# First attention: row maxima taken over two units of 1024 columns, exponent scores in a ring of two banks

## What was changed

The maxima scores get four banks in place of three, as two units of two banks: both heads of a step lie in one unit, and one reduction of 1024 columns takes their four maxima per partition in place of two reductions of 512. TensorE waits for a free unit once per step. The exponent scores get two banks (4 and 5) in place of three, and ScalarE still takes the exponent head by head. ScalarE's wait before it reads the query projection is written in another form.

```diff
--- before.py
+++ after.py
@@ -37,7 +37,7 @@
 
 
     NT, SLOTS = 6, 8
-    RING = 3
+    RING, EXP_BANK = 2, 4
     NSTACK = 5
 
 
@@ -510,9 +510,7 @@
                                ACT.Abs, accum_out=wsum[:, w:w + 1]).then_inc(S["w1_abs"], 1)
 
             def evac_q(b):
-                act.wait_ge(S["q_ps"], b + 1)
-                if b <= APART:
-                    act.wait_ge(S["k_ps"], b + 1)
+                act.wait_ge(S["k_ps" if b <= APART else "q_ps"], b + 1)
                 if b:
                     act.wait_ge(S["rest_ready"], b)
                 act.activation(nat[:, 0:F], PS[:, 7, 0:F], ACT.Identity, bias=bq[:, 0:1]).then_inc(S["nat_ready"], 1)
@@ -537,7 +535,7 @@
                 for e in range(2):
                     n = 2 * pairs + e
                     act.wait_ge(S["t_ps"], n + 1)
-                    act.activation(prob[:, u % 4, 2 * F * e:2 * F * (e + 1)], PS[:, RING + n % RING, :],
+                    act.activation(prob[:, u % 4, 2 * F * e:2 * F * (e + 1)], PS[:, EXP_BANK + n % RING, :],
                                    ACT.Exp, scale=SCALE0).then_inc(S["prob_ready"], 1)
 
             def evac_maxima(b):
@@ -743,18 +741,19 @@
                     dve.wait_ge(S["q_ps"], b - 1)
                 normalise(0, b, xn[:, b % 2, :]).then_inc(S["xn_ready"], 1)
 
-            def row_max(b, k):
-
-                n = 16 * b + k
-                dve.wait_ge(S["s_ps"], n + 1)
-                if k == 0 and b:
+            def row_max(b, pr):
+
+                n = NP * b + pr
+                dve.wait_ge(S["s_ps"], 2 * n + 2)
+                if pr == 0 and b:
                     dve.wait_ge(S["m_parts"], 2 * b)
-                pr, e = k // 2, k % 2
-                dve.tensor_reduce(m32[:, :, e, pr], PS[:, n % RING, :].rearrange("p (w s) -> p w s", w=2),
+                bank = 2 * (n % RING)
+                dve.tensor_reduce(m32[:, :, :, pr].rearrange("p w e -> p e w"),
+                                  PS[:, bank:bank + 2, :].rearrange("p e (w s) -> p e w s", w=2),
                                   AX.X, ALU.max, negate=True).then_inc(S["s_max"], 1)
 
             def split_maxima(b):
-                dve.wait_ge(S["s_max"], 16 * (b + 1))
+                dve.wait_ge(S["s_max"], NP * (b + 1))
                 if b:
                     dve.wait_ge(S["m_ps"], b)
                 dve.tensor_copy(mparts[:, :, 0, :, :], m32[:, :, :, :]).then_inc(S["m_parts"], 1)
@@ -831,8 +830,8 @@
                 if i + 1 < NB:
                     norm_x(i + 1)
                 for k in range(16):
-                    if 2 <= i < NB + 2:
-                        row_max(i - 2, k)
+                    if 2 <= i < NB + 2 and k % 2 == 0:
+                        row_max(i - 2, k // 2)
                     if i >= 5 and k == (1 if i == LAST else RECIP_AT):
                         recip_sums(i - 5)
                     if i == 8 and k == 8:
@@ -1090,15 +1089,15 @@
                 mm.then_inc(S["v_ps"], 1)
 
             def scores_for_max(b, k):
-                n = 16 * b + k
+                pr, e = k // 2, k % 2
+                n = NP * b + pr
                 if k == 0:
                     pe.wait_ge(stacked(b), stacked_count(b))
-                if n >= RING:
+                if n >= RING and e == 0:
                     pe.wait_ge(S["s_max"], n - RING + 1)
-                pr, e = k // 2, k % 2
                 z, head = b % NSTACK, slice(64 * e, 64 * e + 64)
                 for tt in range(2):
-                    mm = pe.matmul(PS[:, n % RING, tt * F:(tt + 1) * F], qst[head, z, pr, tt * P:(tt + 1) * P],
+                    mm = pe.matmul(PS[:, 2 * (n % RING) + e, tt * F:(tt + 1) * F], qst[head, z, pr, tt * P:(tt + 1) * P],
                                    kst[head, z, pr, :], start=True, stop=True)
                 mm.then_inc(S["s_ps"], 1)
 
@@ -1127,7 +1126,7 @@
                     pe.wait_ge(S["prob_ready"], n - RING + 1)
                 z, pr, head = b % NSTACK, pair(u), slice(64 * e, 64 * e + 64)
                 for st in range(2):
-                    mm = pe.matmul(PS[:, RING + n % RING, st * F:(st + 1) * F],
+                    mm = pe.matmul(PS[:, EXP_BANK + n % RING, st * F:(st + 1) * F],
                                    kst[head, z, pr, st * P:(st + 1) * P], qst[head, z, pr, :],
                                    start=True, stop=True)
                 mm.then_inc(S["t_ps"], 1)
@@ -1209,7 +1208,7 @@
                 pe.wait_ge(S["a_bf"], b + 1)
                 if b == 0:
                     pe.wait_ge(S["w1_done"], 3)
-                    pe.wait_ge(S["s_max"], 16 * NB)
+                    pe.wait_ge(S["s_max"], NP * NB)
                 if b == 1:
                     pe.wait_ge(S["prob_ready"], 2 * NP * NB)
                 if b >= 2:
```

## What the kernel has to compute

```python
def _L0_xattn_ref(target, source, target_mask, source_mask, Wq, bq, Wk, bk, Wv, bv):
    ...
    dot = jnp.einsum('bhdt,bhds->bhts', q, k) / math.sqrt(HEAD_DIM)
    mask = target_mask[:, :, :, None] * source_mask[:, :, None, :]
    dot = mask * dot - (1.0 - mask) * NEG
    amap = jax.nn.softmax(dot, axis=-1) * mask
    out = jnp.einsum('bhts,bhds->bhdt', amap, v)
    return out.reshape(b, HEADS * HEAD_DIM, t)

x = x + jnp.tanh(g_xattn[0]) * _L0_xattn_ref(_layernorm(x, axis=-1), ctx_2048, mask, mask, Wq, bq, Wk, bk, Wv, bv)
x = x + jnp.tanh(g_ffn[0]) * _L0_ffn_ref(_layernorm(x, axis=-1), ...)
x = x + jnp.tanh(g_xattn[1]) * _L1_xattn_ref(_layernorm(x, axis=-1), ctx_2048, ctx_2048)
x = x + jnp.tanh(g_ffn[1]) * _L1_ffn_ref(_layernorm(x, axis=-1), ...)
```

## Baseline

| quantity | value |
| --- | --- |
| time, median of 3 runs | 367.28 us (364.94 to 368.49) |
| the profiled execution's own time | 361.62 us |
| its span in the trace | 359.8 us |
| mean granted TensorE clock | 0.977 |
| TensorE matmul busy | 290.5 us (81%) |
| VectorE busy | 290.3 us (81%) |
| ScalarE busy | 190.4 us (53%) |
| GpSimd busy | 120.8 us (34%) |

### One profiled run, no edit

How to read it: one execution, slowest core, us unless ns; L and a number is a source line. 1 busy time by engine, 2 the same in 40 slices (tenths; PEclk the granted TensorE clock), 3 DMA queues, 4 the chain that set the end, 5 groups by cost and what they waited for, 6 DMA issues and landing times.

```text
span 359.8 us, 6016 instructions
## 1 busy us (share of the span) xinstructions
PE 290.5 (81%) x2082; PEld 144.2 (40%) x2082; DVE 290.3 (81%) x598; ACT 190.4 (53%) x331; POOL 120.8 (34%) x184
## 2 busy tenths in 40 slices
PE   2267879899898988893776768889888789999994
PEld 1121334344343433331354544445556534444441
DVE  1739756988878899998999896888897497888885
ACT  1232238777888777872565336667666243333332
POOL 1752404163746436863368831222211100000000
PEclk9999999999999999999799889999999999999998
DMA  5577655658467000430000200000000000000000
GB/s 169 199 191 227 193 159 197 189 208 237 140 193 207 7 5 2 130 109 0 1 2 1 94 26 0 2 1 2 2 0 2 2 1 1 15 15 15 31 15 29
DMA packets 34886, 27.14 MB, mean 75 GB/s; under 512 B 2936, under 2 KB 34184, under 8 KB 34600
## 3 DMA queue, kind: packets, MB, share of 16 engines
q1 hardware_dynamic: 34856, 26.75, 24.2%
HBM read 19.27 MB, written 8.20 MB: 76 GB/s over the span
## 4 chain that ended last, share of the span: by engine, by line
PE 41%; DVE 33%; issue 7%; ACT 7%; DMA 5%; SPq 4%; POOL 2%; ACTq 0%; DVEq 0%; POOLq 0%
PE PS L1356 13%; DVE m L753 5%; PE PS L1101 4%; PE PS L1146 4%; DVE m L923 3%; PE PS L1130 3%; DVE qst L924 3%; DVE recip_z L769 3%; PE PS L1274 2%; PE PS L1303 2%; PE PS L1399 2%; DVE amax L881 2%; DVE wide L875 2%; SPq L267 2%; ACT wide L540 2%
## 5 line engine op out<-in xcount | busy, mean ns | idle before, releaser
L753 DVE TENSOR_REDUCE m<-PS 128x2 f32<-128x512 f32 x128 | 80.5, 681 | 23.4 <-PE PS L1101 23.0
L540 ACT ACTIVATE wide<-PS 128x512 f32<-128x512 f32 x128 | 68.8, 596 | 25.4 <-PE PS L1130 24.7
L1101 PE MATMUL PS<-kst,qst 64*128 64x256 bf16 x256 | 50.6, 310 | 9.4 <-DMA kst<-qk_rows 4.7
L1146 PE MATMUL PS<-wide,vz 128*32 128x256 f32 x512 | 41.8, 398 | 1.8 <-ACT ozs L562 1.5
L705 ACT ACTIVATE hr<-hr 128x512 f32<-128x512 f32 x32 | 20.2, 630 | 40.1 <-DVE hr L989 40.1
L1130 PE MATMUL PS<-qst,kst 64*128 64x256 bf16 x256 | 35.4, 283 | 3.0 <-DMA qst<-maxima 2.6
L1101 PEld LDWEIGHTS PS<-kst,qst 64*128 64x128 bf16 x256 | 18.3, 100 | 43.5 <-DVE m L753 23.9
L1356 PE MATMUL PS<-w1f,xt 128*128 128x512 f32 x64 | 32.8, 594 | 0.0
L1356 PE MATMUL PS<-w2f,xt 128*128 128x512 f32 x64 | 32.7, 592 | 0.0
L989 DVE TENSOR_TENSOR hr<-PS,wide 128x512 f32<-128x512 f32 x32 | 22.0, 689 | 9.3 <-PE PS L1356 8.3
L1033 DVE SCALAR_TENSOR_TENSOR acc<-hr,gates,acc 128x256 f32<-128x256 f32 x56 | 26.9, 481 | 1.2
(11 more groups left out here) (142 smaller groups left out, 537.6 us busy)
## 6 DMA issues: line engine op xcount, KB each, us to landing
qst<-qk_rows SPq DMA_DIRECT2D x8, 512.0 KB, 4.0
kst<-qk_rows SPq DMA_DIRECT2D x8, 512.0 KB, 5.4
qk_rows<-parts SPq DMA_DIRECT2D x8, 384.0 KB, 2.7
qk_rows<-parts SPq DMA_DIRECT2D x8, 256.0 KB, 3.1
qk_rows<-parts SPq DMA_DIRECT2D x8, 128.0 KB, 3.0
gate_mask<-in_mask_rows SPq DMA_DIRECT2D x1, 1024.0 KB, 7.7
w1f<-in_w_t SPq DMA_DIRECT2D x1, 1024.0 KB, 7.5
w2f<-in_w_t SPq DMA_DIRECT2D x1, 1024.0 KB, 8.2
```

The lines of the kernel that those rows point to most:

```text
L540: act.activation(prob[:, u % 4, 2 * F * e:2 * F * (e + 1)], PS[:, RING + n % RING, :], ACT.Exp, scale=SCALE0).then_inc(S["prob_ready"], 1)
L753: dve.tensor_reduce(m32[:, :, e, pr], PS[:, n % RING, :].rearrange("p (w s) -> p w s", w=2), AX.X, ALU.max, negate=True).then_inc(S["s_max ...
L1101: mm = pe.matmul(PS[:, n % RING, tt * F:(tt + 1) * F], qst[head, z, pr, tt * P:(tt + 1) * P], kst[head, z, pr, :], start=True, stop=True)
L1146: mm = pe.matmul(PS[32 * j:32 * j + 32, 6, what * F:(what + 1) * F], w[:, c0:c0 + 32], p, start=(g == 0), stop=(g == 7), skip_group_check= ...
```

## A guess before measuring

In the first attention TensorE, VectorE and ScalarE were taken as nearly balanced, holding each other through the PSUM rings. Added waiting of 5 us less 2 us saved gave 3 us slower: 370.3 us, range 362 to 377 us.

## On the chip

The kernel now needs 4.3% more time.

The changed kernel took 381.01 us (median of 10 runs, 377.82 to 381.9), the kernel before 366.69 us (median of 10): the ratio is 1.0431 with a 95% interval of 1.0383 to 1.0479. Some executions of each kernel take over 1.5% longer than its fastest; ratios and intervals leave these out, so they differ a little from the ratio of two medians. The profiled execution took 379.58 us. Its span is 377.8 us, 18.0 us longer than before, at a mean granted TensorE clock of 0.932 in place of 0.977.

What follows compares the result with a forecast made beforehand.

Steps and rivals of the forecast that it cites:

- the sum: First attention: 5 us of more waiting less 2 us of removed work, 3 us slower.
- the exponent ring: First attention: losing one bank loses about one exponent of 0.60 us, which absorbed ScalarE's evacuations between exponents.
- 5 us of added waiting: Maxima and exponent banks: 0.6 to 0.7 us more waiting per stage over eight stages, part taken up by existing idle time.
- 2 us of saved work: VectorE's paired reductions: 0.06 us for each of 64 pairs, 3.8 us at most, counted as 2 us.
- the maxima ring: Maxima score banks: about 0.5 us left for VectorE's other work shrinks to almost nothing; part of the 5 us.
- The coarse maxima unit: Two-bank maxima unit: free after 1.22 us instead of 0.68 us, while TensorE returns after about 1.3 us.
- A fourth bank: Maxima banks: TensorE might run ahead through VectorE's interruptions, cutting the 11.9 us wait; about 362 us, faster by over 1%: 0.24.
- The gain: VectorE's reductions: a pair at 1.20 us becomes one of 1.14 us, counted as 2 us in all.

## Afterwards

### Why the prediction was wrong: the clock and the reciprocal were missing from the sum

The changed kernel is 4.3% slower (ratio 1.0431, 1.0383 to 1.0479; medians 381.01 and 366.69 us) where 370.3 us with a range of 362 to 377 us was forecast. The direction held, the size did not.

**The main cause.** Two things that the change does to the order of work lengthen TensorE's waits at the borders of the stages, and behind some of these waits TensorE's clock falls to half. With ten additional small matmuls at the start of five stages the changed kernel took 370.22 us, 10.8 us less, although it did 50 matmuls more. The ratio to the kernel before was 1.0065 (1.0020 to 1.0111), but that kernel was slower in this round; against its 366.69 us it would be 1.0096. The profiled stages 6 and 8, granted a mean clock of 0.83 and 0.67, had taken 18.96 and 20.90 us; filled they took 17.17 and 15.31 us at 1.00. The five stages from 5 to 9 took 77.6 us before, 90.8 us changed and 83.9 us filled. At least 6.9 us of the 13.2 us there is thus lost only when TensorE is not kept busy. The rest, at most 6.3 us, is waiting and the filling's own time, and the two are not separated. On this the Trainium skill, page "TensorE: Matmul & The Clock Gate", section "A second HAM failure mode: psum-queue depth-cycling", tells of a kernel that cycles through PSUM banks and leaves TensorE idle between its groups of matmuls often enough that the clock goes down and up again. This case's trace of the changed kernel agrees, with the clock at 0.50 between 86 and 90 us and between 122 and 134 us; the kernel before cycles through its banks as well, and its clock stayed at 1.00 in all five stages.

**First of the two: the exponent ring.** The prediction said that two banks in place of three take away the slack that hid ScalarE's other work. That held. With the exponent ring alone cut to two banks the kernel took 371.28 us, a ratio of 1.020 (1.0095 to 1.0306), TensorE's weight loads waited 9.6 us for exponents in place of 2.2 us, and TensorE's step from one group of values to the next took 1.41 us in place of 1.12 us. Even this part contains the clock: a profiled stage at a mean clock of 0.67 took 20.66 us, and with TensorE kept busy at that border the same stage took 15.31 us.

**Second: the reciprocal, which the prediction did not see.** VectorE takes the reciprocal of the softmax sums at place 12 of the 16 places of a stage. With a reduction at every place this came after 13 heads; with one at every second place it comes after 14. The query projection of the next batch writes the bank that the reciprocal reads, so TensorE waits for it: 3.3 us over two projections in place of 1.1 us, once 1.66 us with the clock falling right behind. Moving the reciprocal behind the 14th head in the otherwise unchanged kernel cost 2% (1.021, 1.0068 to 1.0352). Part of these 2% may again be the clock: the four executions ran from 368.42 us at a mean clock of 0.969 to 374.49 us at 0.950. With both rings resized and still one reduction per head the same move took the ratio from 1.0209 to 1.0393 (370.45 to 376.76 us). Taking it after 12 heads brought the changed kernel's median to 374.23 us. The 1.75 us of the instruction did not change; only its place did.

**The step that failed.** The sum was 5 us of added waiting less 2 us of saved work. It priced a wait of TensorE at its own length and had no term for TensorE's clock, without a reason; in the kernel before the clock had been 1.00 from 60 to 160 us. In the runs 1.33 us of waiting had behind it some 13 us at half clock, and that stage of 20.90 us took 15.31 us with the filling, at full clock. The sum also had no term for the later place of the reciprocal, which alone cost 2%. And it laid part of the waiting to the maxima ring, where TensorE's weight loads waited 6.5 us less than before.

**The coarse maxima unit.** The prediction held that TensorE would wait longer for a unit that comes free only after a reduction of 1.22 us. Its weight loads waited less: 5.4 us in place of 11.9 us. The kernel with two exponent banks and four maxima banks released one by one, reciprocal after 14 heads, took 376.76 us, a ratio of 1.0393 (1.0294 to 1.0493); on top of that the changed kernel has only the pairing and the other form of ScalarE's wait, and the intervals overlap. So the two together cost 0.4% by these ratios, which is not resolved, and the main harm of the pairing, as far as the runs show, is that it moves the reciprocal. A fourth bank without pairing bought nothing either: 1.0209 with it, 1.020 without.

**The gain.** The 2 us expected from fewer and longer reductions show in no time. VectorE's reductions were busy 76.8 us in place of 80.5 us, but it was idle 39.1 us in place of 23.4 us ahead of them: it had been made to wait for TensorE.

**What stays open.** Why one wait is followed by a fall and another is not. In the kernel before with only the later reciprocal, a wait of 1.42 us at the same border left the clock at 1.00. The changed kernel with the filling and with the reciprocal after 12 heads is a warning too: the filling had to wait 1.33 us itself, a fall followed in stage 9, and it took 374.41 us. Behind stage 9 the changed kernel adds 3.6 us in the profiled executions. There the same 1110 matmuls ran at a mean clock of 0.93 in place of 0.96 and were busy 7.0 us longer, so the clock has a part in it, but no run shows what starts these later falls; the profiled execution of the filled kernel had one too, with a mean clock of 0.73 between 290 and 300 us. What the other form of ScalarE's wait does was not measured alone.

### What to carry to other kernels

When PSUM banks are moved from one ring to another, look at which ring's slack hides another engine's detours, and not only at which engine is busiest. When a loop body is made coarser, check every instruction that is placed by the loop's index: a reciprocal that slid by one head cost about 2%, as much as the lost bank. And where TensorE is nearly full, price an added wait with the clock that may follow it: a few spare matmuls in the gap are a cheap test of that.

### What the runs showed of the hardware

A fall of the clock outlasted the wait ahead of it by far: behind a wait of 1.66 us about 7 us at half clock, behind one of 1.33 us about 13 us, while the trace showed TensorE as busy throughout. A busy share near full is thus no sign that TensorE is fast. In stage 8 of the changed kernel 142 matmuls were busy 19.50 us at a mean clock of 0.67; in the kernel before 144 were busy 12.98 us at 1.00.

Matmuls of 64 rows on different halves of the rows run side by side. Even heads lie in partitions 0 to 63, odd heads in 64 to 127, and the trace of the kernel before shows the maxima scores of an odd head and the exponent scores of the next even head starting together. By the kernel they go to different banks:

```profile
138.15 0.28 PE L1101 MATMUL PS<-kst,qst 64*128 64x256 bf16 x1
138.15 0.28 PE L1130 MATMUL PS<-qst,kst 64*128 64x256 bf16 x1
```

So the order of heads also sets how much of TensorE's work overlaps. The Trainium skill, page "TensorEngine Tiling (Array Packing)", section "Gotcha 1: PSUM Pressure", says that different row tiles write to different PSUM banks and cannot access the same one at the same time. The two rows above agree in that they write to two banks; no run here puts both into one.
